# An attention and expert layer: 128 no-operations ahead of TensorE's program, and GpSimd's normalisation ahead of both rotary sums

### Which function is being tuned?

```python
xn = rmsnorm(x, norm_w)
q, k, v = split(xn @ w_qkv)            # 16 heads of 64
q, k = rope(q), rope(k)                # x * cos + x_rot * sin
k_s, v_s = concat(pm_k, k), concat(pm_v, v)   # per segment of 64 tokens
attn = softmax(mask(q_s @ k_s.T * 64 ** -0.5))
x = layernorm(x + (attn @ v_s) @ w_out + b_out)
w = softmax(x @ gate_w + gate_b); w = where(w >= 0.1, w, 0); w = w / sum(w)
x = layernorm(x + sum_e w[:, e] * (x @ expert_w[e] + expert_b[e]))
```

### Which lines change?

128 no-operations are put in front of TensorE's instructions. In the steps that have both, GpSimd now normalises before the subtraction as well as before the addition; the waits ahead of the subtraction on earlier moves stay ahead of both.

```diff
+PAD = 128
...
                             pool.wait_ge(moved_first, COPIED_FIRST.index((m - ROPED, eo)) + 1)
+                    if inside(n):
+                        normalize(n, u % 2)
                     pool.wait_ge(sin_done, m + 1)
                     pool.tensor_tensor(roped[:, q, 0, :], prod[:, r, 0, :], prod[:, r, 1, :], ALU.subtract
                                        ).then_inc(add_done[0], 1)
-                if inside(n):
+                elif inside(n):
                     normalize(n, u % 2)
                 if inside(m):
                     pool.wait_ge(rope_done, 2 * (m + 1))
                     pool.tensor_tensor(roped[:, q, 1, :], prod[:, r, 2, :], prod[:, r, 3, :], ALU.add
                                        ).then_inc(add_done[1], 1)
...
+            for _ in range(PAD):
+                pe.nop()
             run(pe, step)
```

### What does the profiler show before the change?

The page is one execution under the profiler, slowest core; times in us unless marked ns, Lnnn a source line. Parts: engine busy times, 40 slices in busy tenths (PEclk is TensorE's granted clock), DMA queues, the critical chain, the costliest instruction groups (busy, mean ns, idle before and its releaser), DMA issues.

```text
span 565.5 us, 17907 instructions
## 1 busy us (share of the span) xinstructions
PE 494.9 (88%) x6192; PEld 398.4 (70%) x6192; DVE 383.6 (68%) x950; ACT 372.1 (66%) x1635; POOL 358.8 (63%) x457
## 2 busy tenths in 40 slices
PE   1848988999999996999799997999889999988772
PEld 1525777778878885888587885788767888767651
DVE  4944687576768773787567784787747778745476
ACT  4367876878787773887567775777747777656310
POOL 2717664766786674877647773867748776745434
PEclk9979998999999997999989997999979999989986
DMA  7236433333243332332323333233323332320000
GB/s 209 67 99 160 110 81 76 94 100 81 68 104 100 82 86 68 78 103 71 91 67 81 94 94 84 61 100 75 86 76 77 100 85 72 86 58 10 12 1 28
DMA packets 104193, 46.36 MB, mean 82 GB/s; under 512 B 76496, under 2 KB 95440, under 8 KB 104112
## 3 DMA queue, kind: packets, MB, share of 16 engines
q1 hardware_dynamic: 104112, 45.19, 31.0%
HBM read 9.77 MB, written 2.10 MB: 21 GB/s over the span
## 4 chain that ended last, share of the span: by engine, by line
PE 62%; DVE 10%; POOL 9%; issue 8%; ACT 6%; DMA 3%; SPq 2%; POOLq 0%; DVEq 0%; ACTq 0%
PE ps_o L1034 8%; PE ps_p L1024 7%; PE ps_s L1065 7%; PE ps_t L1009 5%; PE ps_qk L964 5%; PE ps_qk L966 4%; PE ps_qk L965 4%; DVE prod L806 4%; ACT prob L570 3%; PE ps_s L1058 2%; PE ps_p L1021 2%; PE ps_qk L995 2%; POOL roped L485 2%; PE ps_v L952 2%; PE ps_v L950 2%
## 5 line engine op out<-in xcount | busy, mean ns | idle before, releaser
L479 POOL TENSOR_TENSOR roped<-prod 128x512 f32<-128x512 f32 x64 | 82.3, 1286 | 135.9 <-DVE prod L806 135.8
L806 DVE TENSOR_TENSOR prod<-ps_qk,angle 128x512 f32<-128x512 f32 x248 | 155.8, 680 | 13.7 <-PE ps_qk L966 13.2
L570 ACT ACTIVATE prob<-ps_s,neg_max 128x80 f32<-128x80 f32 x512 | 160.3, 355 | 4.2 <-DVE neg_max L828 4.2
L570 ACT ACTIVATION_READ_ACCUMULATOR prob<-ps_s,neg_max 128x1 f32 x512 | 120.6, 236 | 0.0
L585 ACT COPY values<-ps_v 64x256 f32<-64x256 f32 x256 | 93.9, 367 | 39.3 <-PE ps_v L952 36.2
L828 DVE TENSOR_REDUCE neg_max<-ps_s 128x8 f32<-128x640 f32 x64 | 52.5, 821 | 86.8 <-PE ps_s L1065 86.6
L518 ACT COPY probT_seg<-ps_t 128x512 f32<-128x512 f32 x64 | 37.5, 586 | 94.7 <-PE ps_v L1013 94.5
L421 POOL TENSOR_TENSOR prob_seg<-prob,rden 128x512 f32<-128x512 f32 x64 | 66.8, 1043 | 31.7 <-DVE rden L867 31.6
L485 POOL TENSOR_TENSOR roped<-prod 128x512 f32<-128x512 f32 x64 | 82.5, 1290 | 0.0
L1034 PE MATMUL ps_o<-probT_seg,values 64*64 64x64 f32 x2048 | 73.7, 221 | 0.1
L1034 PEld LDWEIGHTS ps_o<-probT_seg,values 64*64 64x64 f32 x2048 | 64.9, 135 | 8.0 <-issue 0.6
(11 more groups left out here) (116 smaller groups left out, 916.7 us busy)
## 6 DMA issues: line engine op xcount, KB each, us to landing
kT<-roped SPq DMA_DIRECT2D x256, 64.0 KB, 2.1
qT<-roped SPq DMA_DIRECT2D x252, 64.0 KB, 2.0
x_in<-in_x SPq DMA_DIRECT2D x8, 256.0 KB, 3.1
x_res<-in_x SPq DMA_DIRECT2D x8, 256.0 KB, 3.0
out_dram<-r_x SPq DMA_DIRECT2D x16, 128.0 KB, 1.9
angle<-in_cos SPq DMA_DIRECT2D x16, 64.0 KB, 2.6
angle<-in_sin SPq DMA_DIRECT2D x16, 64.0 KB, 2.6
qT<-in_wqk SPq DMA_DIRECT2D x2, 256.0 KB, 5.5
```

What stands on the lines that cost most here:

```text
L479: pool.tensor_tensor(roped[:, q, 0, :], prod[:, r, 0, :], prod[:, r, 1, :], ALU.subtract).then_inc(add_done[0], 1)
L570: last = nc.scalar.activation(prob[:, r, i, :], score[:, i % 2, i // 2, :], ACT.Exp, bias=neg_max[:, r, i:i + 1], accum_out=den[:, r, i:i ...
L806: last = nc.vector.tensor_tensor(prod[:, r, k, :].rearrange("p (t q) -> p t q", q=P), bank[:, part, :].rearrange("p (t q) -> p t q", q=P), ...
```

### What were the times without the change?

| what | value |
|---|---|
| time, median of 3 | 564.04 us |
| profiled execution: time / span | 567.33 / 565.5 us |
| TensorE busy | 494.9 us, 88% |
| VectorE / ScalarE / GpSimd busy | 383.6 / 372.1 / 358.8 us |
| chain that ended last: PE, DVE, POOL, issue | 62%, 10%, 9%, 8% |
| mean granted TensorE clock | 0.947 |
| instructions executed | 17907 |
| code packets: two queues | 61 with 1.00 MB, 20 with 0.16 MB |
| GpSimd's subtraction, addition, normalisation of segments | 1.29, 1.29, 1.04 us each, 64 times |

### What was predicted before the run?

The prediction took the kernel to be bound by TensorE, busy 494.9 us of a 565.5 us span. Its terms: 564.0 - 6 (code stops) - 3 (earlier normalisation) + 3 (later moves) = 558 us, range 551 to 566 us.

### Faster or slower?

Change in run time: +5.8%.

The changed kernel takes 597.79 us (median of 4 runs, 594.55 to 599.9) against 564.14 us for the kernel before (median of 4 runs): a ratio of 1.0584, with an interval of 1.0546 to 1.0622. It is 33 us slower.

What follows compares the result with a forecast made beforehand.

Steps and rivals of the forecast that it cites:

- The no-operations would give back 6 of the 7.2 us: At the loop's return on TensorE: 128 no-operations shift the code by about half a packet, giving back about 6 us.
- The second fetch: Code stop after eight of 32 score products: some 150 instructions before the next packet, instead of some 25, would cover it.
- the 65 bytes an instruction: Estimate from 17907 instructions and 1.16 MB of code packets, by which 128 no-operations move the loop about half a packet.
- An earlier normalisation would give 3 us: On GpSimd: normalising before the 1.29 us subtraction returns perhaps 3 of TensorE's 7.2 us wait for normalised probabilities.
- Later moves would cost 3 us: Rotated halves move 1 to 3 us later; three score waits, 6.6 us in all, grow by about 3 us together.
- The way to the other side: The stop only moves within the loop and later moves delay more half groups than three: about 568 us; chance of slower 0.20.

### Why was the prediction wrong?

The main cause of the 33 us is the new place of the subtraction on GpSimd. With the no-operations alone the kernel took 566.76 us beside 566.06 us, a ratio of 1.0, so GpSimd's new order has the whole loss. Before, the subtraction filled the time in which the reciprocals that the normalisation needs were not there yet, and hardly delayed it. Now GpSimd idles through that time (192.6 us ahead of the normalisation, 31.7 before) and runs normalisation, subtraction and addition in one piece behind the reciprocals. Counted from VectorE's maximum over the scores of the step, on average over groups 3 to 6 (four passes of the loop), the normalisation began 0.17 us earlier and the subtraction ended 2.5 us later.

- **The no-operations would give back 6 of the 7.2 us that TensorE stands for code behind the loop's four returns, after eight of 32 score products.** This step failed: the no-operations never reached TensorE, as the built program has none, and the gain was nothing. That the stop hangs on the code's address held, and by more than said: 128 real instructions in the same place removed not only the stop after eight products but also the one on the return, and the time fell by 22 us (ratio 0.9586), with 25 code packets in place of 61. The mechanism was another than foreseen. The second fetch was to be covered by more work ahead of it; instead none of these packets came from 210 to 453 us, over the last four of the loop's five passes. That 128 was a good shift was luck: the 65 bytes an instruction behind it came from dividing the code fetched by the instructions executed, and the same division gives 32 bytes for the kernel with 128 real instructions (0.57 MB, 18035 instructions). The step's size was wrong too: it counted the second stops alone, 7.2 us, while the first stops cost another 9.0 us, and behind them came a stretch at a granted clock of 0.50 (1.2 GHz), from 281 to 287 us at one return. With 128 real instructions the clock stayed at 1.00 through the return, and a group, one pass of the loop, became 6.0 us shorter. The Trainium skill, "Runtime: NRT & Kernel Launch", section "Instruction fetch mechanics", says that code is refilled in blocks of 16 KiB, that TensorE has 128 KiB for it, and that a taken branch out of the window of two blocks at hand has to fetch first. The trace of the kernel before agrees with the block (1.00 MB in 61 packets) and with the stop on a return. The kernel with 128 real instructions does not agree with a window of two blocks: the loop's code, nine packets a pass before, then stayed at hand over four returns.
- **An earlier normalisation would give 3 us.** TensorE's wait for probabilities fell from 7.2 to 4.9 us, 2.3 us. For this wait the size was about right.
- **Later moves would cost 3 us.** This is the step on which the sign hung, and it failed. It took the three waits there were, 6.6 us, and let them grow; it did not ask how much slack the moves had at the other thirteen half groups (half of the heads of a group, 16 in all). SyncE issues eight moves one after another in some 5 us, and the next half's scores need the last. A subtraction 2.5 us later used up that slack at nearly every half: 15 waits, 33.4 us. Of those, 11.8 us stand at the loop's four returns, where TensorE had stood 9.0 us for code before; so some 18 us of these waits are new.
- **What GpSimd does behind and beside the sums was left out.** The prediction had no term for it. With four wide moves a step in place of eight (queries and keys in another order of rows, so other scores), the waits for moves fell to 1.4 us, yet the new order still cost 20 us (577.71 against 557.96 us). VectorE's layer norms waited for GpSimd's reciprocal roots, now behind one more sum of 1.28 us: 7.5 us in all, and in the changed kernel itself 7.1 us in place of 3.2. When those roots and the sums of experts were put ahead of the rotary sums, that wait fell from 7.5 to 2.7 us, but the time only to 574.59 us, which is no clear gain. VectorE's small operations then ran beside the sums and lasted until they ended. In the changed kernel, too, the same 950 instructions kept VectorE busy for 395.4 us in place of 383.6. The Trainium skill, "SBUF — State Buffer", section "SBUF: two separate sides", says that VectorE and GpSimd share one pair of ports as an exclusive lock, held for a whole instruction, which concerns VectorE's operations with two inputs in SBUF and those in a mode that uses two ports. The trace agrees for the first kind: an operation with two inputs on 16 elements took 1.21 us beside a sum and 0.18 us earlier in the same group, and a reduction with one input took 0.17 us beside the second sum.
- **The way to the other side** was named (later moves at more halves), at 568 us; it came with 30 us more. The range, 551 to 566 us, rested on small terms of 3 to 6 us, and took no account of the two paths together.

The paths overlap: with the new order in two steps of eight alone (the last part of each half) the kernel took 588.47 us, and with it in the other six 591.02 us. So no sum by path is given. What stays open is how the 20 us that the order still costs with wide moves divide between waiting for GpSimd's results, the shared ports and the later sums themselves.

### What carries over to other kernels?

An operation that fills the time in which its engine waits costs little (here it held the normalisation up by 0.17 us); moved behind the wait, it delays all that follows on that engine, and all that hangs on these results, so before such a move ask for each consumer how much slack it has, not only for those that already wait. Where a loop's return stops TensorE for code, try the loop's address: a few real instructions ahead of it can be worth more than any order, but look in the built program whether they are there. When removing one wait brings back little, look for the next one behind it before the first is blamed for all.

### What did the runs show of the hardware?

- TensorE's loop can run without fetching its code again, depending on where it starts: 61 or 25 code packets, 64.5 or 58.5 us a group, for a shift of 128 instructions; with 25 packets, none came over the last four of the loop's five passes.
- The 128 real instructions, each with two waits on a semaphore that was full by 0.95 us, held TensorE's first product until 14.89 us; it had waited for its data until 8.88 us.
- VectorE's operations on 2 to 16 elements with two inputs in SBUF took 0.16 to 0.18 us at their shortest and up to 1.21 us beside a GpSimd sum of 1.28 us.
- SyncE's queue takes some 0.6 us for each move, at the median 0.60 us for 64 KB on 32 partitions and for 128 KB on 64. The eight of a step so fill 5 us of a step of 6.5 to 8.4 us, and late moves of one part delayed those of the next by 0.9 us in one step.
